# Tiles without edges, a last attention half, and sixteen offsets at once

**Trace summary.** The page is one execution under the profiler, slowest core; times in us unless marked ns, Lnnn a source line. Parts: engine busy times, 40 slices in busy tenths (PEclk is TensorE's granted clock), DMA queues, the critical chain, the costliest instruction groups (busy, mean ns, idle before and its releaser), DMA issues. The chain is left out here.

```text
span 12061.2 us, 158917 instructions
## 1 busy us (share of the span) xinstructions
PE 6622.2 (55%) x37108; PEld 5080.8 (42%) x37109; DVE 5145.4 (43%) x14154; ACT 3100.5 (26%) x5721; POOL 8290.2 (69%) x8992
## 2 busy tenths in 40 slices
PE   1366666678599999974333333333333354444443
PEld 1244444468555555553333333333333344444442
DVE  6355555555466655652111111211111255555555
ACT  4122222211454444431111111111111132222223
POOL 3677777744177777766777777777777757777773
PEclk6688888899899999986555555655565556666665
DMA  5733333367344444443333334333333355555553
GB/s 186 167 104 104 104 104 104 105 199 247 103 130 134 134 134 133 133 136 99 105 106 107 105 109 122 100 106 105 105 105 109 115 158 168 169 171 169 168 168 82
DMA packets 1141632, 1571.51 MB, mean 130 GB/s; under 512 B 392219, under 2 KB 871105, under 8 KB 1078672
## 3 DMA queue, kind: packets, MB, share of 16 engines
q1 hardware_dynamic: 870128, 994.47, 25.3%
q0 software_dynamic: 271392, 575.74, 17.7%
HBM read 917.86 MB, written 651.63 MB: 130 GB/s over the span
## 5 line engine op out<-in xcount | busy, mean ns | idle before, releaser
L1469 POOL DMA_INDIRECT E_got<-table,E_idx x3136 | 2962.5, 945 | 1022.9 <-issue 955.1
L1546 PE MATMUL ps<-E_got,E_onehot 128*128 128x128 f32 x6272 | 1455.5, 425 | 2460.7 <-DMA E_got<-table,E_idx 2402.5
L1546 PEld LDWEIGHTS ps<-E_got,E_onehot 128*128 128x128 f32 x6272 | 1351.8, 327 | 2564.2 <-issue 2564.2
L2091 POOL DMA_INDIRECT m_got<-table,idx x1568 | 1483.6, 946 | 707.5 <-issue 473.9
L1803 POOL DMA_INDIRECT by_source<-to_send,pos_i x1568 | 1528.1, 975 | 489.7 <-issue 454.5
L2337 POOL DMA_INDIRECT a_got<-table,a_idx x1568 | 1479.7, 944 | 554.6 <-issue 477.5
L1480 DVE COPY E_idx<-src_T 128x8 int32 (+1 forms) x392 | 88.7, 226 | 3146.1 <-PE ps L1546 3145.3
L1575 ACT ACTIVATE E_sums<-ps 128x512 f32<-128x512 f32 x784 | 468.5, 598 | 3486.6 <-PE ps L1546 3486.6
L2456 PE MATMUL ps<-a_msg,a_onehot 128*128 128x136 f32 x3136 | 614.1, 371 | 47.7 <-ACT a_sums L2483 47.7
L2456 PEld LDWEIGHTS ps<-a_msg,a_onehot 128*128 128x128 f32 x3136 | 567.6, 270 | 76.4 <-ACT a_sums L2483 76.4
L1739 PE MATMUL ps<-of_bucket,up_to 128*128 128x400 bf16 x392 | 162.5, 415 | 770.7 <-DVE of_bucket L1691 685.5
(11 more groups left out here) (455 smaller groups left out, 13636.3 us busy)
## 6 DMA issues: line engine op xcount, KB each, us to landing
runs<-E_sums SPq DMA_DIRECT2D x196, 1024.0 KB
g_rows<-by_source SPq DMA_DIRECT2D x124, 1056.0 KB
runs<-a_sums SPq DMA_DIRECT2D x98, 1088.0 KB
ranks_in<-ranks_d SPq DMA_DIRECT2D x99, 1024.0 KB
rows_in<-by_run SPq DMA_DIRECT2D x1568, 64.0 KB
runs<-m_sums SPq DMA_DIRECT2D x98, 1024.0 KB
E_got<-table,E_idx POOLq DMA_INDIRECT x3136
ea<-edge_attr SPq DMA_DIRECT2D x97, 512.0 KB
```

The source lines that it names most:

```text
L1469: nc.gpsimd.indirect_dma_start(got[:, v, t, :], None, tab_in, bass.IndirectOffsetOnAxis(ap=idx4[:, v, t:t + 1], axis=0)).then_inc(gathered ...
L1546: ins = nc.tensor.matmul(bank(2 * (v % 2) + t // 4)[:, (t % 4) * F:(t % 4 + 1) * F], onehot[:, v, t, :], got[:, v, t, :], start=True, stop ...
L2091: nc.gpsimd.indirect_dma_start(got[:, v, t, :], None, tab_in, bass.IndirectOffsetOnAxis(ap=idx4[:, v, t:t + 1], axis=0)).then_inc(gathered ...
```

**Old kernel.**

| what | value |
|---|---|
| time, median of 3 | 12072.92 us (12066.64 to 12073.34) |
| profiled execution, its own time | 12062.9 us |
| its span | 12061.2 us |
| busy: PE, DVE, ACT, POOL | 55%, 43%, 26%, 69% of the span |
| mean granted clock of TensorE | 0.73 of full speed |
| gathers of the two edge passes (L1469) | 3136, mean 945 ns, 2962.5 us busy |
| gathers of the message pass (L2091) | 1568, mean 946 ns |
| gathers of the attention (L2337) | 1568, mean 944 ns |
| additions of the sums by source (L1897) | 496, 217.0 us busy, 2531.4 to 3072.0 us |

**Reference program.**

```python
def layer(x):                      # four kinds, L0 .. L3; F = 128
    rows = table[src]              # one row of 128 floats (L3: 144) per edge
    msg  = f(rows, ...)            # L0: by source, L1: with edge features and a gate,
                                   # L2: plain rows, L3: attention over the edges of a destination
    return segment_sum(msg, dst)   # added by destination
x = layernorm(x + L0(x))           # mean over messages, then two dense steps
x = layernorm(x + L1(x))           # 64 edge features, MLP, sigmoid gate
x = layernorm(x + L2(x))           # two graph convolutions one after the other
x = layernorm(x + L3(x))           # exp(score - max) / sum, 4 heads
```

**Patch.** Three things are done. In the last lap of the message pass and of both edge passes, the last unit gathers 3 tiles instead of 8, and in the last attention half 11 instead of 16; the last laps are written out behind their loops, and waits on the gathers count accordingly. The last attention half leaves out the preparation for a next one (`turned_ranks`, `kd_of_edges`, `kd_of_runs`, and one load of ranks). In `source_sums` GpSimd reads the sixteen offsets of a lap of four units with one call at the start of the lap, instead of four at the start of each unit.

```diff
+REAL = -(-E // TE)
...
+    LAST_V, LAST_TILES = (REAL - 1) // UT % 4, (REAL - 1) % UT + 1
...
 edge_pass (message_pass alike), gpsimd:
-                with pool.Fori(0, NPASS) as i:
+                def unit(i, v, tiles=UT):
+                    pool.wait_ge(idx_ready[v].sem, idx_ready[v].at(i + 1))
+                    pool.sem_inc(pause.sem, 1)
+                    for t in range(tiles):
+                        nc.gpsimd.indirect_dma_start(got[:, v, t, :], None, tab_in, bass.IndirectOffsetOnAxis(
+                            ap=idx4[:, v, t:t + 1], axis=0)).then_inc(gathered[v].sem, 16)
+
+                with pool.Fori(0, NPASS - 1) as i:
                     for v in range(4):
...
+                        unit(i, v)
+                for v in range(4):
+                    unit(NPASS - 1, v, LAST_TILES if v == LAST_V else UT)
...
 source_sums, gpsimd:
-                def add(n, parity):
-                    _, at = nc.values_load_multi_w_load_instructions(
-                        sum_at[0:1, bass.ds(n * GU, GU)], engines=(mybir.EngineType.Pool,), min_val=0,
-                        max_val=(BUCKETS - 1) * SUM_W)
+                def add(n, parity, at):
                     pool.wait_ge(sum_read.sem, sum_read.at(n + 1))
...
                 with pool.Fori(0, LAPS) as i:
+                    _, places = nc.values_load_multi_w_load_instructions(
+                        sum_at[0:1, bass.ds(i * GU * RINGS, GU * RINGS)], engines=(mybir.EngineType.Pool,), min_val=0,
+                        max_val=(BUCKETS - 1) * SUM_W)
                     for v in range(RINGS):
-                        add(RINGS * i + v, v % 2)
+                        add(RINGS * i + v, v % 2, places[GU * v:GU * (v + 1)])
...
 attention_pass:
+        LAST_HALF = REAL - (2 * NPASS - 1) * HB
...
-                    for t in range(HB):
+                    last_half = isinstance(n, int) and n == 2 * NPASS - 1
+                    for t in range(LAST_HALF if last_half else HB):
...
-                    turned_ranks(n + 1, 1 - s, lap2 + s)
+                    if not last_half:
+                        turned_ranks(n + 1, 1 - s, lap2 + s)
...
-                    kd_of_edges(n + 1)
+                    if not (isinstance(n, int) and n == 2 * NPASS - 1):
+                        kd_of_edges(n + 1)
...
-                    kd_of_runs(n + 1)
+                    if not (isinstance(n, int) and n == 2 * NPASS - 1):
+                        kd_of_runs(n + 1)
...
-                sp.wait_ge(hot_ready.sem, hot_ready.at(2 * NPASS - 1))
-                load_ranks(NPASS, 0)
```

More of the change, by code:

```diff
@@ L1437, in build @@
     last_rows = runs[(TE - 1) * NT:TE * NT, :].rearrange("(c p) f -> p c f", p=BP)
+    LAST_V, LAST_TILES = (REAL - 1) // UT % 4, (REAL - 1) % UT + 1
+    assert (REAL - 1) // (4 * UT) == NPASS - 1 and LAST_V == 3
     def edge_pass(name, tab_in):
@@ L1462, in _ @@
             def _(pool):
-                with pool.Fori(0, NPASS) as i:
-                    for v in range(4):
[L1466 to L1470, removed]
+                def unit(i, v, tiles=UT):
[5 more added lines that the diff above has]
+                with pool.Fori(0, NPASS - 1) as i:
+                    for v in range(4):
+                        unit(i, v)
+                for v in range(4):
+                    unit(NPASS - 1, v, LAST_TILES if v == LAST_V else UT)
             @block.vector
@@ L1537, in turn_carried, with unit @@
                     ins.then_inc(carried_turned.sem, 1)
-                def unit(i, v):
+                def unit(i, v, tiles=None):
                     n = 4 * i + v
                     pe.wait_ge(onehot_ready[0].sem, onehot_ready[0].at(n + 1))
-                    pe.wait_ge(gathered[v].sem, gathered[v].at(16 * UT * (i + 1)))
+                    pe.wait_ge(gathered[v].sem, gathered[v].at(16 * tiles if tiles else 16 * UT * (i + 1)))
                     wait(pe, evacuated[0], 2 * n - 2)
@@ L1559, in _ @@
                 turn_carried()
-                with pe.Fori(TURN + 1, NPASS) as i:
+                with pe.Fori(TURN + 1, NPASS - 1) as i:
                     for v in range(4):
                         unit(i, v)
+                for v in range(4):
+                    unit(NPASS - 1, v, UT * (NPASS - 1) + (LAST_TILES if v == LAST_V else UT))
             @block.scalar
@@ L1605, in edge_pass @@
             idx_ready[v].close(NPASS)
-            gathered[v].close(16 * UT * NPASS)
+            gathered[v].close(16 * (UT * NPASS - (UT - LAST_TILES if v == LAST_V else 0)))
         onehot_ready[0].close(4 * NPASS)
@@ L2199, in step @@
                         if r % 2 == 0:
-                            dve.wait_ge(gathered[r // 2].sem, gathered[r // 2].at(16 * UT * ((i + 1) if u >= 3 else i)))
+                            lap = (i + 1) if u >= 3 else i
+                            short = isinstance(lap, int) and lap == NPASS and r // 2 == LAST_V
+                            dve.wait_ge(gathered[r // 2].sem, gathered[r // 2].at(
+                                16 * (UT * (NPASS - 1) + LAST_TILES) if short else 16 * UT * lap))
                         wait(dve, c["z_ready"], g + 1)
@@ L2369, in half @@
                                             ).then_inc(onehot_ready[s].sem, 1)
-                    dve.wait_ge(gathered[g].sem, gathered[g].at(16 * HB * (lap3 + 1)))
+                    last_half = isinstance(n, int) and n == 2 * NPASS - 1
+                    dve.wait_ge(gathered[g].sem, gathered[g].at(
+                        16 * (HB * lap3 + LAST_HALF) if last_half else 16 * HB * (lap3 + 1)))
                     dve.sem_inc(pause.sem, 1)
@@ L2523, in attention_pass @@
             idx_ready[g].close(laps + 1)
-            gathered[g].close(16 * HB * laps)
+            gathered[g].close(16 * (HB * laps - (HB - LAST_HALF if g == (2 * NPASS - 1) % 3 else 0)))
         evacuated[0].close(16 * NPASS)
@@ L2527, in attention_pass @@
         for s in range(2):
-            ranks_loaded[s].close(16 * (NPASS + 1 - s))
+            ranks_loaded[s].close(16 * NPASS)
         for k in (hot_ready, run_kd_ready, run_kd_out, edge_kd_ready):
-            k.close(2 * NPASS + 1)
+            k.close(2 * NPASS)
         for k in ("ea_out", "ea_turned", "hid_ready", "hid_out", "ef_ready", "ef_out", "z_ready", "msg_out"):
```

**Effect.** The kernel needs nearly the same time, 0.48% less.

The changed kernel took 12014.2 us (median of 6, 12007.86 to 12020.96), against 12072.56 us for the kernel before in the same six rounds: 58.4 us less, a ratio of 0.9952 with a 95% interval of 0.9940 to 0.9964.

The account below looks back on a forecast made before the run. GpSimd was taken as the bound, by its gathers at pass ends and its work in the sums by source. Pass ends of 26.6 us plus 5 us made 32 us, predicting 12041 us, range 12012 to 12053 us.

Parts of the forecast that it names:

- the ends of the four passes: Ends of message, both edge and attention passes: fewer gathers and no next-half preparation give 6.2 + 6.2 + 5.2 + 3.5 + 5.5 = 26.6 us.
- the sums by source: GpSimd's offset reads: cost seems to go by offset, not call; 0.15 us saved in each of 31 laps, 5 us.
- a reading of sixteen offsets that overlaps: Sums by source: if reading sixteen overlapped, up to 60 us more could go, until TensorE binds.
- The ends of the edge passes: Last unit of each edge pass: five gathers fewer are 6.3 us, within the 8.49 us wait; about 6.2 us each.
- The message pass: Its end: VectorE waits 6.68 us for the last gather, partly hiding other TensorE work; 5.2 us counted.
- The attention: Last half: five gathers fewer give about 3.5 us, limited by TensorE; dropping the next half's preparation about 5.5 us.
- The way to the other side: Sums by source: sixteen registers at once cost GpSimd 1.5 us more per lap, 46 us over 31 laps; near 12092 us.

**Why the prediction was right in direction and short by half.**

The change made the kernel 58.4 us faster (ratio 0.9952, 0.9940 to 0.9964); 32 us were forecast: 27 us from the ends of the four passes and 5 us from the sums by source. Both sources are real and both were taken too small. The main cause of the outcome is the ends of the passes, where the kernel no longer gathers tiles without edges: with that alone the kernel took 12070.29 us against 12100.74 us, 30.4 us less (17 to 40 us by its interval, 27.8 us by the lengths of the passes). Reading sixteen offsets with one call alone made it 20.8 us faster (12079.94 us; 6 to 29 us), and the stage of these sums is 21.8 us shorter in the changed kernel. The remaining 7 us are the attention's preparation for a half that does not exist, by the attention's length with and without it (1982.7 and 1975.7 us on one chip).

That the time lies just inside the forecast range is partly luck: the range was drawn around a sum of 32 us, and the one way to a larger gain that was named, a reading of sixteen offsets that overlaps, did not happen.

**The sums by source: 5 us forecast, 19 to 22 us measured. This is the step that failed.** GpSimd was rightly named as the bound: it waited only some 24 us of 540 us for ScalarE, and when its gaps shrank, the stage went from 540.1 to 518.3 us. But the forecast took the price of an offset from TensorE (5.59 us for sixteen, 0.35 us each), found it near the 1.5 us that GpSimd spends on four, and concluded that the cost goes by offset and not by call. One size of call on each of two engines cannot split the two. Even so its own figures left 0.4 us a lap (6.0 less 5.6 us), and it counted 0.15 us. One call per lap leaves 5.63 us ahead of the lap's first addition and 0.41 us ahead of the other three units, 6.86 us in sum where four calls had left 7.48 us. With the same sixteen offsets at the same place but in four calls, the gap was 6.23 us and the stage 18.4 us longer (536.7 against 518.3 us): a call costs 0.20 us by itself. The gap of one unit before, 1.77 us, less the 0.41 us that a unit without a call still shows and the 0.20 us of the call, leaves 1.16 us for four offsets, 0.29 us each, if the rest of the gap is the same in both kernels. The gap of the call of sixteen bears it out: 0.41 us, 0.40 us taken for the loop's jump, 0.20 us and 16 x 0.29 us are 5.65 us, and 5.63 us were measured. Three calls fewer in 31 laps are 19 us; what makes up the other 2 to 3 us of the stage stays open. The offsets' own cost, 16 x 0.29 = 4.6 us a lap, is still there, as the forecast had it.

**The ends of the edge passes: 6.2 us each forecast, 9.5 and 9.9 us measured.** Five gathers fewer at 1.25 us were right. The forecast held everything behind the last gather constant, and two things there changed. First, the empty tiles' offsets are all 0, so each of those gathers fetched the same row 128 times, and these landed late: 4.14 us from the last gather's end to the first matmul, against 1.95 us afterwards, when that was set by the matmuls before. With the gathers put back but pointed at scattered rows it was 1.60 us, against 4.75 us with row 0 on the same chip, and around these gathers the DMA engines were busy for 22% of the time instead of 63%. That is about 2.2 us of a pass. Second, TensorE had waited 8.49 us and ran its last unit at a mean clock of 0.64 in 3.47 us; now the last unit follows at once, at 0.83 in 2.47 us. That is 1.0 us. 6.2 + 2.2 + 1.0 gives 9.4 us. The clock's part is read from these rows; no run changed it alone. The Trainium skill says on the page "Perfetto Trace Analysis", section "Matmul Optimizations", that the matmul engine scales its power by its utilization and that matmuls should therefore run back to back in batches. This trace agrees with the second: the same sixteen matmuls took 2.47 us right behind others and 3.47 us after a wait.

**The message pass: 5.2 us forecast, 5.1 us measured** (3.9 us with the empty tiles left out and nothing else changed). The limit that was seen, TensorE's work that the wait had hidden, is what binds now: VectorE's last groups wait 1.1 to 1.5 us each for TensorE and no longer for a gather.

**The attention: 9.0 us forecast (3.5 for the gathers, 5.5 for the preparation), 10.9 us measured**, of which 3.4 to 3.8 us are the gathers and 7.0 us the preparation, by the kernel with only the empty tiles left out (1982.7 us, between 1986.1 and 1975.7 us on one chip). The chain was read rightly: the scores now wait for TensorE to finish the half before, and the last sums start 0.10 us after VectorE has built the messages (11723.36 + 2.29 to 11725.75). The gathers were sized rightly, and the preparation was worth 1.5 us more than forecast: its comparison on VectorE stood ahead of the messages, and its 5.59 us of issue and its matmuls ahead of the sums, which began 4.71 us after the messages (11771.54 + 2.28 to 11778.53) and now 0.10 us. The comparison had put the messages off by another 1.2 us. These rows make 5.8 us of the 7.0; where the rest arises stays open.

**The way to the other side**, that sixteen registers at once would cost GpSimd more than four times four, did not happen; nor did the reading of sixteen overlap so far that TensorE would bind: in the changed kernel TensorE was busy 459.64 us of the 518 us, and GpSimd, which waited only 23 us for ScalarE, still sets the pace.

**What to carry to other kernels.**

The price of a register read is to be taken from the engine that does it, and split into call and element by two sizes of call on that engine; another engine's rate can hide the part that a change saves. Padding is not idle work of ordinary cost: when all its offsets are the same, its gathers land late, and where they come last in a pass they hold up its end by more than their number. At the end of a stage the sum is not only what is removed: what waited behind it may run at another clock.

**What the runs showed of the hardware.**

After the last of five gathers of 128 rows of 512 bytes that all have one address, the consumer waited 4.1 to 4.8 us from the end of GpSimd's instruction; with scattered rows it waited 1.6 to 1.7 us. Around these gathers the DMA engines were busy for 63% of the time at 38 GB/s, against 22% at 56 GB/s. The gather instructions themselves went on at the same 1.25 us. Which part of the memory path makes the difference, the runs do not show.

On GpSimd, one call that reads offsets into registers cost 0.20 us and each offset in it 0.29 us. On TensorE, 5.59 us without matmuls stood ahead of the use of sixteen offsets; the runs do not split them into call and offsets.
